# Eleven gathered weight groups on new dates, and the end of the layers in a new order

## The chip, the core and the metric

The kernel runs on one core of a Trainium2 chip. A core has engines that run side by side, each through its own list of instructions in order: TensorE (PE, matrix products, with its weight loads as PEld), VectorE (DVE), ScalarE (ACT) and GpSimd (POOL). SyncE (SP) issues most of the transfers. The engines wait for one another through semaphores alone. The metric is the device time of one execution in microseconds (us); lower is better.

## What is computed

One sequence of 2048 tokens of width 512 goes through a small network, is added to its own input and normalised, goes through a gated feed-forward block, and is added and normalised again:

```python
x = layernorm(x + attn(x))     # attn: 512 -> 64, four layers, 64 -> 512
x = layernorm(x + ffn(x))

# attn, each of its four layers, h is (2048, 64)
y = silu(layernorm(h)); y = conv_over_the_sequence(y); h = h + y * scl
y = silu(layernorm(h) @ w1.T + b1) @ w2.T + b2;        h = h + y

# ffn: the weights are rows of one codebook of 8192 x 8 numbers
Wg, Wu = codebook[idx_gate], codebook[idx_up]     # (1376, 512) each
Wd = codebook[idx_down]                           # (512, 1376)
ffn(x) = (silu(x @ Wg.T) * (x @ Wu.T)) @ Wd.T
```

So the feed-forward weights must first be looked up, eight numbers at a time, and that look-up is most of this kernel.

## The kernel before, in words

**Two ways to look a weight up.** The 1376 inner rows are cut into ten tiles of 128 and a rest of 96. A tile has two *units*, gate (even) and up (odd), 22 in all, and a unit is built of 16 *quads* in four turns of four. For a quad, SP spreads a row of split indices over all partitions (`bc`, a transfer of 256 KB in memory traffic, line 303), DVE turns it into a comparison matrix (`one_hots`, four instructions, line 1067), PE multiplies it with the codebook (`candidates`, eight matmuls, line 658), DVE picks the right rows (`choose`, line 1085), and after each fourth quad PE adds the four results into the unit's bank (`add_up`, line 703). The second way is a gather by POOL: 16 indirect DMAs bring one turn of a unit, which saves four quads (`gather_up`, line 387). The units with a gathered turn are listed in `POOLED`: all ten odd ones and the even ones of the tiles in `BOTH`. Before, that makes twelve groups and 304 quads. PE turns a gathered group into place with 16 small matmuls (`turn_up`, line 720).

**The down weights** are gathered by POOL alone (`gather_down`, line 398), in four quarters a tile, 16 DMAs in a quarter (12 in the rest tile).

**POOL's order.** POOL has one list: the quarters of all tiles in turn, 44 of them, and `UP_AFTER` says ahead of which quarter each up group stands. An up group waits until the unit of the group two places before has been added up (two buffers); the first quarter of tile k waits until PE has turned the down weights of tile k-3 (three buffers). Everything behind a waiting gather waits too.

**The stages.** First a setup. Then the layers: 16 items (four layers, four chunks of 512 tokens), with the quads of the first two units and four more between them. Then the layers' end: the last items finish, and 16 tiles of 128 tokens are each projected (`project`), added to x, measured, scaled (`normalize` on ACT), turned (`turn_x1`, four transposes on PE) and split into two parts (`keep_x1` on ACT, `keep_lo` on DVE). Then the feed-forward stages k = 0 to 9, which work on tile k (`hidden`, and `down` in the odd ones) while the quads of tile k+1 are looked up, 28 quads to a stage (24 in stage 4, whose even unit is pooled too), four quads ahead of the unit's border. Then the rest tile and the output.

In stage k the odd unit of tile k+1 is added up at quad 25 of 28, so an up group that waits for it starts three quads ahead of the stage's end.

Of the kernel before, what the change touches and what calls it, by code (L numbers as in the profile page):

```python
# [10 lines left out]
ALU = mybir.AluOpType  # L11
# [14 lines left out]
def build(nc, a, out):  # L26
# [6 lines left out]
    NC = T // C  # L33
# [14 lines left out]

    BOTH = (0, 5)
    POOLED = sorted([2 * k + 1 for k in range(FULL)] + [2 * k for k in BOTH])  # L50
    UP_AFTER = (0, 0, 4, 7, 13, 17, 20, 24, 25, 26, 30, 33)

# [57 lines left out]
    def quads_in(t):  # L110

        slots = AHEAD_QUADS - EARLY
        return range(EARLY + -(-t * slots // ITEMS), EARLY + -(-(t + 1) * slots // ITEMS))

    def states_through(t):
# [49 lines left out]
    with ctx:  # L165
# [251 lines left out]
        def _(act):  # L417
# [13 lines left out]
            def root(dst, src):  # L431
                return act.activation(dst, src, ACT.Abs_reciprocal_sqrt, bias=eps[0:dst.shape[0], :])
# [134 lines left out]


            root1(ITEMS)
            root2(ITEMS - 2)  # L570
            square2(ITEMS - 1)
            silus(ITEMS - 2)
            square1(ITEMS + 1)
            root1(ITEMS + 1)
            root2(ITEMS - 1)
            for n in range(NT + 2):
                if n == 2:
                    silus(ITEMS - 1)
                    square1(ITEMS + 2)
                if n == 4:  # L580
                    root1(ITEMS + 2)
                if n == 5:
                    square1(ITEMS + 3)
                if n == 7:
                    root1(ITEMS + 3)
                if n >= 2:
                    keep_x1(n - 2)
                if 1 <= n <= NT:
                    normalize(n - 1, n, "x1_made")
                if n < NT:  # L590
                    act.wait_ge(s["aggregated"], n + 1)
                    root(rstd[:, n:n + 1], mv[:, n, 1:2]).then_inc(s["rstd_made"], 1)

# [62 lines left out]
        def _(pe):  # L656
# [197 lines left out]
            def mixed(i):  # L854
                pe.wait_ge(s["damped"], i + 1)
                if i:
                    pe.wait_ge(s["h_mid"], i)
                if i >= 2:
                    pe.wait_ge(s["h_made"], min(ITEMS - NC + 1, i - 1))
                mm(bank[0][:, :], mix[:, i // NC, :], d).then_inc(s["mixed"], 1)  # L860

            def variance1(i):
                pe.wait_ge(s["sq1_made"], i + 1)
                if i >= 3:
                    pe.wait_ge(s["ff_made"], min(ITEMS, i - 2))
# [11 lines left out]
            def back(i):  # L877
                pe.wait_ge(s["ff_made"], i + 1)
                pe.wait_ge(s["h_mid"], i + 2 if i < ITEMS - 3 else ITEMS)
                if i:  # L880
# [5 lines left out]
            def spread(i):  # L886
                pe.wait_ge(s["normed2"], i + 1)
                pe.wait_ge(s["rs1_made"], min(ITEMS + 2, i + 3))
                pe.wait_ge(s["rs2_made"], i + 1)
# [82 lines left out]
            for n in range(1, NT + 1):  # L972
                if n == 3:
                    variance1(ITEMS + 2)
                    back(ITEMS - 1)
                if n == 6:
                    variance1(ITEMS + 3)
                if n + 1 < NT:
                    project(n + 1)
                if n == 1:  # L980
                    spread(ITEMS - 1)
                if n in AHEAD_STEPS:
                    hidden(0, P, 0, n - AHEAD_STEPS[0], len(AHEAD_STEPS))
                turn_x1(n - 1)

# [47 lines left out]
        def _(v):  # L1033
# [263 lines left out]
            for t in range(ITEMS):  # L1297
# [32 lines left out]
                if c:  # L1330
# [3 lines left out]
                                     ).then_inc(s["scanned"], 1)  # L1334

            damp(ITEMS - 1)
            for b in range(2):

                v.memset(hn[b][D:D + 1, :], 1.0)
            norm_last(0)  # L1340
            norm2(ITEMS - 2)
            add_mixed(ITEMS - 1)
            add_back(ITEMS - 3)
            for n in range(NT + 2):
                if n == 1:
                    norm2(ITEMS - 1)
                    add_back(ITEMS - 2)
                if n == 2:
                    norm_last(1)
                if n == 4:  # L1350
                    add_back(ITEMS - 1)
                if n == 5:
# [6 lines left out]
                if 1 <= n <= NT:  # L1359
# [4 lines left out]
                if n >= 2:  # L1364
                    keep_lo(n - 2)
                if n < NT:
# [93 lines left out]
```

## Time and profile before

| | us |
|---|---|
| median of 3 runs | 2121.69 (2121.16 to 2126.09) |
| the profiled execution, its own time | 2117.34 |
| its span, first to last instruction | 2115.6 |
| PE, DVE, POOL, ACT busy in the span | 1287.4, 995.4, 875.0, 259.8 |

The profile is one execution of the program on the chip. Its page gives the busy share of each engine in 40 equal slices of the span (a digit is tenths). Other views give the waits (who waited for what, in total, how often, longest), the windows (how long each engine was busy in a stretch, and how many instructions it ran there) and the groups of instructions by line. "remote" and "issue" as the end of a wait mean that the profile shows no instruction that ended it.

### The profile page before, as it was taken

The page shows a single profiled execution, that of the slowest core. Times are in us where ns is not written, and L with a number is a line of the kernel's source. Part 1 is how long each engine was busy: PE and PEld are TensorE (multiplying, and loading weights), DVE is VectorE, ACT ScalarE, POOL GpSimd, SP SyncE. Part 2 cuts the span into 40 slices and gives each one's busy share as a digit, 9 for nine tenths or more (in the row PEclk, how much of TensorE's full clock was granted, in tenths as well). Part 3 has the DMA queues.
Part 4 walks back from the last instruction along what each step waited for, and adds up shares of the span by engine and source line. Part 5 has one row for each costly group of instructions (what it writes and reads, how often), then busy time and mean ns, then how long its engine had stood idle before and what let it go on. Part 6 is the DMA issues. An engine that isn't in the chain of part 4 may idle for free.

```text
span 2115.6 us, 16819 instructions
## 1 busy us (share of the span) xinstructions
PE 1287.4 (61%) x5595; PEld 884.9 (42%) x5595; DVE 995.4 (47%) x2158; ACT 259.8 (12%) x393; POOL 875.0 (41%) x895
## 2 busy tenths in 40 slices
PE   1127996128950982882595881593594212599998
PEld 1014442005640761660373560372372100477786
DVE  0028896117830760760473560372382000478875
ACT  0002786013000000000000000000000000000013
POOL 6730487752076037047205557307317777000000
PEclk6568999559985995895797985797697555699999
DMA  7002121001220221221121221121131111123222
GB/s 144 4 7 47 43 47 19 3 2 42 86 43 8 64 58 14 71 67 13 42 60 38 63 67 9 38 64 28 37 85 28 8 13 8 35 60 92 76 53 80
DMA packets 96972, 93.59 MB, mean 44 GB/s; under 512 B 53549, under 2 KB 57909, under 8 KB 96886
## 3 DMA queue, kind: packets, MB, share of 16 engines
q1 hardware_dynamic: 64692, 83.86, 14.2%
q0 software_dynamic: 28160, 3.66, 4.7%
q10 hardware_dynamic: 4034, 4.98, 0.8%
q8 instruction: 46, 0.75, 0.2%
q14 instruction: 40, 0.33, 0.1%
HBM read 87.53 MB, written 4.90 MB: 44 GB/s over the span
## 4 chain that ended last, share of the span: by engine, by line
PE 48%; another core or an unknown queue 32%; issue 12%; DVE 7%; ACT 1%; DMA 0%; DVEq 0%; SPq 0%; ACTq 0%
PE cand L658 25%; PE bank L658 22%; DVE one_hot L1067 4%; DVE chosen L1085 1%; PE cand L838 1%; DVE work L1043 1%; DMA work<-in_L_ffn_idx_up 0%; ACT xt L446 0%; DVE work L1333 0%; DVE x L1043 0%; ACT x L510 0%; DVE h L1287 0%; DVE prod L1043 0%; DVE act_lo L1043 0%
## 5 line engine op out<-in xcount | busy, mean ns | idle before, releaser
L658 PE MATMUL cand<-one_hot,book 128*128 128x512 f32 (+1 forms) x2432 | 669.2, 420 | 469.6 <-DVE one_hot L1067 245.9
L1067 DVE TENSOR_SCALAR one_hot<-bc,low_of 128x512 fp32r<-128x512 uint16 (+1 forms) x1216 | 503.3, 478 | 598.7 <-remote 449.1
L405 POOL DMA_INDIRECT stage_down<-in_L_ffn_codebook,idx_down x688 | 673.0, 978 | 260.9 <-issue 209.5
L658 PEld LDWEIGHTS cand<-one_hot,book 128*128 128x128 f32 x2432 | 475.8, 201 | 667.5 <-issue 285.3
L394 POOL DMA_INDIRECT stage_up<-in_L_ffn_codebook,idx_up x192 | 200.0, 1042 | 664.4 <-PE bank L658 602.5
L1085 DVE SCALAR_TENSOR_TENSOR chosen<-bc,high_of,cand 128x512 f32<-128x512 uint16 (+1 forms) x304 | 221.8, 730 | 149.1 <-remote 102.0
L658 PE MATMUL bank<-x1t_hi,w 128*128 128x512 f32 (+1 forms) x704 | 249.7, 410 | 32.6 <-issue 32.4
L658 PEld LDWEIGHTS bank<-x1t_hi,w 128*128 128x128 f32 (+1 forms) x704 | 136.3, 194 | 72.9 <-issue 42.7
L658 PE MATMUL bank<-x1t_lo,w 128*128 128x512 f32 (+1 forms) x352 | 141.8, 403 | 15.9 <-issue 15.8
L658 PE MATMUL bank<-chosen,adder 128*32 128x512 f32 (+1 forms) x608 | 99.4, 610 | 54.9 <-issue 54.9
L603 ACT ACTIVATE prod<-bank 128x512 f32<-128x512 f32 (+1 forms) x44 | 26.3, 599 | 738.2 <-remote 423.9
L610 ACT ACTIVATE act_hi<-prod 128x512 fp32r<-128x512 f32 x40 | 25.4, 634 | 604.5 <-DVE prod L1043 515.8
L658 PE MATMUL bank<-wd,act_hi 128*128 128x512 f32 x272 | 84.5, 392 | 3.1 <-DVE x L1043 3.1
L658 PEld LDWEIGHTS bank<-x1t_lo,w 128*128 128x128 f32 (+1 forms) x352 | 68.2, 194 | 30.7 <-issue 16.0
L1043 DVE TENSOR_TENSOR x<-x,bank 128x512 f32<-128x512 f32 x76 | 52.0, 684 | 52.9 <-PE bank L658 28.6
L838 PE MATMUL cand<-ident,x 128*128 128x128 f32 x64 | 14.0, 358 | 98.0 <-issue 75.3
L658 PEld LDWEIGHTS bank<-wd,act_hi 128*128 128x128 f32 x272 | 50.7, 188 | 15.6 <-DVE x L1043 4.8
L838 PEld LDWEIGHTS cand<-ident,x 128*128 128x128 f32 x64 | 9.3, 179 | 110.6 <-issue 82.7
L658 PE MATMUL bank<-wd,act_lo 128*128 128x512 f32 x136 | 53.2, 391 | 0.0
L658 PEld LDWEIGHTS bank<-chosen,adder 128*32 128x32 f32 x608 | 15.4, 109 | 90.1 <-issue 87.5
L658 PE MATMUL bank<-xt,wint 128*128 128x512 f32 x32 | 16.7, 671 | 43.7 <-DVE cols L1043 41.2
L1114 DVE COPY cols<-bank 128x48 f32<-128x48 f32 x1 | 0.2, 209 | 88.1 <-remote 88.1
(182 smaller groups left out, 837.6 us busy)
## 6 DMA issues: line engine op xcount, KB each, us to landing
bc<-index_parts SPq DMA_DIRECT2D x272, 256.0 KB
stage_down<-in_L_ffn_codebook,idx_down POOLq DMA_INDIRECT x688
bc<-index_parts_rest SPq DMA_DIRECT2D x32, 192.0 KB
x<-in_L_attn_x ACTq DMA_DIRECT2D x4, 1024.0 KB, 5.9
out_x<-x SPq DMA_DIRECT2D x16, 256.0 KB, 2.0
stage_up<-in_L_ffn_codebook,idx_up POOLq DMA_INDIRECT x192
index_parts<-parts_t SPq DMA_DIRECT2D x20, 32.0 KB, 1.9
w_in<-in_L_attn_W ACTq DMA_DIRECT2D x2, 256.0 KB
```

The lines of the kernel that those rows point to most:

```text
L394: pool.indirect_dma_start(stage_up[n % UPS][:, j * CS:(j + 1) * CS], None, a["L0_ffn_codebook"], bass.IndirectOffsetOnAxis(ap=idx_up[:, pl ...
L405: pool.indirect_dma_start(stage_down[k % RING][:, q, j * CS:(j + 1) * CS], None, a["L0_ffn_codebook"], bass.IndirectOffsetOnAxis(ap=idx_do ...
L603: act.activation(prod[0:n, c % 2, :], bank[0][0:n, :], ACT.Silu).then_inc(s["gate_silu"], 1)
L610: act.activation(act_of(k)[0][0:n, c * C:(c + 1) * C], prod[0:n, c % 2, :], ACT.Copy).then_inc(s["act_hi_made"], 1)
L658: return pe.matmul(dst, lhs, rhs, start=start, stop=stop)
L838: done = pe.transpose(turned_x1[tile % 2][:, k * P:(k + 1) * P], x[:, tile, k * P:(k + 1) * P], ident[:, :])
L1043: return v.tensor_tensor(o, x0, x1, op)
L1067: done = v.tensor_scalar(one_hot[quad % 2][:, q, 0:nw], bc[quad % BCS][:, 0:nw], low_of[:, q:q + 1], None, ALU.is_equal)
L1085: v.scalar_tensor_tensor(chosen[quad % CHOSEN][:, 0:nw], bc[quad % BCS][:, nw:2 * nw], high_of[:, 0:1], cand[cand_of(quad)][:, 0:nw], ALU. ...
L1114: v.tensor_copy(cols[:, :, 0:PER_LAYER], bank[2][:, 0:NL].rearrange("p (l k) -> p l k", l=L))
```

## The change

It does three things.

**One group fewer, on other dates.** The even unit of tile 5 is no longer gathered, so there are eleven groups, and its turn is looked up by four more quads (308 in all; stage 4 has 28 quads too). The nine later groups stand each ahead of the first quarter of a tile (parts 4, 8, 12 to 36) instead of at 4, 7, 13, 17, 20, 24, 25, 26, 30, 33.

**The layers' end in another order.** Before, a loop over the 16 tiles begins at once, and the last items stand inside it. Now the projections of tiles 0 to 4 and the last items are written out by hand on PE, ACT and DVE: tiles 0 to 2 are opened (projected, added, measured) between items 13 and 14, their three roots follow in one run, the first two tiles are scaled after the last `silus`, and a table load is written out there.

**A lag.** In steps 5 to 8 the turning and splitting run behind and catch up two tiles a step (`turned_in`, `split_in`, `scaled_in`); from step 9 on the loop is what it was. Waits in `mixed`, `variance1`, `back` and `spread` are fitted to the new order.

```diff
-    BOTH = (0, 5)
+    BOTH = (0,)
     POOLED = sorted([2 * k + 1 for k in range(FULL)] + [2 * k for k in BOTH])
-    UP_AFTER = (0, 0, 4, 7, 13, 17, 20, 24, 25, 26, 30, 33)
+    UP_AFTER = (0, 0, 4, 8, 12, 16, 20, 24, 28, 32, 36)
...
+    def turned_in(n):
+        return {5: (1,), 6: (2, 3), 7: (4, 5), 8: (6, 7)}.get(n, (n - 1,))
+    def split_in(n):
+        return {5: (0,), 6: (1,), 7: (2, 3), 8: (4, 5), 9: (6, 7)}.get(n, (n - 2,))
+    def scaled_in(n):
+        return {5: (3,), 6: (4, 5)}.get(n, (n - 1,))
...
@@ ScalarE @@
+            root2(ITEMS - 2)
             root1(ITEMS)
-            root2(ITEMS - 2)
-            square2(ITEMS - 1)
-            silus(ITEMS - 2)
             square1(ITEMS + 1)
             root1(ITEMS + 1)
+            silus(ITEMS - 2)
+            square2(ITEMS - 1)
             root2(ITEMS - 1)
-            for n in range(NT + 2):
-                if n == 2:
-                    silus(ITEMS - 1)
-                    square1(ITEMS + 2)
...
+            for n in range(3):
+                tile_root(n)
+            square1(ITEMS + 2)
+            silus(ITEMS - 1)
+            act.preload_act_table(ACT.Abs_reciprocal_sqrt)
+            normalize(0, 1, "x1_made")
+            normalize(1, 2, "x1_made")
+            root1(ITEMS + 2)
+            tile_root(3)
+            normalize(2, 3, "x1_made")
+            tile_root(4)
+            square1(ITEMS + 3)
+            for n in range(5, NT + 2):
+                if n == 6:
                     root1(ITEMS + 3)
+                for t in split_in(n):
+                    keep_x1(t)
+                if n <= NT:
+                    for t in scaled_in(n):
+                        normalize(t, t + 1, "x1_made")
                 if n < NT:
+                    tile_root(n)
...
@@ TensorE @@
+            back(ITEMS - 3)
             variance1(ITEMS)
             variance2(ITEMS - 2)
             mixed(ITEMS - 1)
-            back(ITEMS - 3)
+            variance1(ITEMS + 1)
             project(0)
             spread(ITEMS - 2)
             project(1)
-            variance1(ITEMS + 1)
+            project(2)
+            back(ITEMS - 2)
             variance2(ITEMS - 1)
-            back(ITEMS - 2)
-            for n in range(1, NT + 1):
-                if n == 3:
-                    variance1(ITEMS + 2)
-                    back(ITEMS - 1)
+            project(3)
+            spread(ITEMS - 1)
+            project(4)
+            back(ITEMS - 1)
+            variance1(ITEMS + 2)
+            turn_x1(0)
+            project(5)
+            for n in range(5, NT + 1):
                 if n == 6:
                     variance1(ITEMS + 3)
                 if n + 1 < NT:
                     project(n + 1)
-                if n == 1:
-                    spread(ITEMS - 1)
                 if n in AHEAD_STEPS:
                     hidden(0, P, 0, n - AHEAD_STEPS[0], len(AHEAD_STEPS))
-                turn_x1(n - 1)
+                for t in turned_in(n):
+                    turn_x1(t)
...
@@ VectorE @@
+            def open_tile(n):
+                v.wait_ge(s["attn_out"], n + 1)
+                tt(x[:, n, :], x[:, n, :], projected[n % 2][:, :], ALU.add).then_inc(s["x_added"], 1)
+                v.wait_ge(s["x_added"], n + 1)
+                measure(n, n)
+                aggregate(n, n)
             damp(ITEMS - 1)
+            add_back(ITEMS - 3)
...
+            norm2(ITEMS - 2)
             norm_last(0)
-            norm2(ITEMS - 2)
             add_mixed(ITEMS - 1)
-            add_back(ITEMS - 3)
-            for n in range(NT + 2):
...
+            open_tile(0)
+            norm_last(1)
+            open_tile(1)
+            open_tile(2)
+            add_back(ITEMS - 2)
+            norm2(ITEMS - 1)
+            for n in range(3):
+                make_shift(n, 1, n + 1)
+            open_tile(3)
+            open_tile(4)
+            add_back(ITEMS - 1)
+            for n in range(5, NT + 2):
...
```

## Rows read from the trace of the kernel before

**Rows 1.** The page: span, and busy tenths of three engines in 40 slices

```profile
span 2115.6 us, 16819 instructions
...
PE   1127996128950982882595881593594212599998
...
DVE  0028896117830760760473560372382000478875
...
POOL 6730487752076037047205557307317777000000
```

**Rows 2.** Waits: who waited, for what, us in total, times, longest

```profile
POOL stage_up L394 <- PE bank L658: 602.5, 9, 108.4
...
DVE one_hot L1067 <- remote: 449.1, 30, 34.1
...
PE cand L658 <- issue: 223.7, 26, 39.8
```

**Rows 3.** Windows: stretch, length, busy (instructions) of PE, PEld, DVE, ACT, POOL, clock, DMA

```profile
1600.00:1801.00 201.00, 37.66 (x84) 19.04 (x82) 14.02 (x28) 1.83 (x3) 152.53 (x160) 0.57 0.11 11
1905.50:1975.10 69.60, 69.60 (x325) 51.87 (x325) 59.65 (x129) 4.90 (x8) 0.00 (x0) 1.00 0.31 87
```

**Rows 4.** Timeline of PE inside the last gather run: start, length, what [idle before]

```profile
1654.72 0.59 PE L658 MATMUL bank<-x1t_lo,w 128*128 128x512 f32 x1 [2.21 <-issue]
1657.52 0.59 PE L658 MATMUL bank<-x1t_hi,w 128*128 128x512 f32 x1 [2.21 <-issue]
```

**Rows 5.** Windows, line 1067 alone (four a quad): nine gather runs, one quiet stretch

```profile
511.80:534.70 22.90, 7.03 (x17) 0.93 0.34 68
580.60:693.80 113.20, 15.65 (x36) 0.67 0.16 27
765.90:854.70 88.80, 10.34 (x24) 0.69 0.15 24
919.20:1033.50 114.30, 13.78 (x32) 0.64 0.14 22
1110.30:1155.70 45.40, 6.88 (x16) 0.77 0.17 32
1180.70:1227.50 46.80, 11.96 (x29) 0.77 0.24 48
1241.00:1354.50 113.50, 17.17 (x41) 0.68 0.17 27
1424.70:1514.20 89.50, 10.42 (x25) 0.69 0.15 24
1578.30:1825.60 247.30, 19.14 (x44) 0.60 0.13 16
...
1905.50:1975.10 69.60, 39.40 (x96) 1.00 0.31 87
```

**Rows 6.** Groups of PE: quads' matmuls in the quiet stretch; turned groups, whole span

```profile
L658 PE MATMUL cand<-one_hot,book 128*128 128x512 f32 (+1 forms) x192 | 48.3, 393 | 0.0
...
L658 PE MATMUL bank<-chosen,adder 128*32 128x512 f32 x48 | 6.4, 605 | 0.0
...
L658 PE MATMUL bank<-ident,stage_up 128*8 128x128 f32 x384 | 12.7, 273 | 0.0
```

**Rows 7.** Windows, all engines as in rows 3, at the layers' end

```profile
340.00:356.00 16.00, 12.40 (x34) 4.38 (x34) 9.63 (x18) 9.92 (x15) 12.34 (x13) 1.00 0.09 3
356.00:461.00 105.00, 21.72 (x40) 8.39 (x38) 13.40 (x30) 13.62 (x23) 79.05 (x84) 0.53 0.08 4
...
470.00:498.00 28.00, 22.83 (x86) 14.30 (x86) 19.92 (x47) 16.64 (x30) 0.00 (x0) 0.78 0.00 1
```

**Rows 8.** Windows, line 838 alone (transposes, four a tile): PE, PEld

```profile
356.00:461.00 105.00, 5.58 (x20) 3.58 (x20) 0.53 0.08 4
...
470.00:498.00 28.00, 7.77 (x40) 5.32 (x40) 0.78 0.00 1
```

**Rows 9.** Groups of POOL, 236.8 to 340 us and 356 to 461 us: busy, mean ns

```profile
L405 POOL DMA_INDIRECT stage_down<-in_L_ffn_codebook,idx_down x48 | 63.0, 1312 | 14.6 <-issue 14.6
...
L405 POOL DMA_INDIRECT stage_down<-in_L_ffn_codebook,idx_down x80 | 75.7, 946 | 24.4 <-issue 24.4
```

More of the change, by code:

```diff
@@ L566, in _, with tile_root @@
                     kept += 1
+            def tile_root(n):
+                act.wait_ge(s["aggregated"], n + 1)
+                root(rstd[:, n:n + 1], mv[:, n, 1:2]).then_inc(s["rstd_made"], 1)
+            root2(ITEMS - 2)
             root1(ITEMS)
-            root2(ITEMS - 2)
-            square2(ITEMS - 1)
-            silus(ITEMS - 2)
             square1(ITEMS + 1)
             root1(ITEMS + 1)
+            silus(ITEMS - 2)
+            square2(ITEMS - 1)
             root2(ITEMS - 1)
-            for n in range(NT + 2):
-                if n == 2:
-                    silus(ITEMS - 1)
-                    square1(ITEMS + 2)
[L580 to L584, printed above, removed]
-                    root1(ITEMS + 3)
[L586 to L589, printed above, removed]
+            for n in range(3):
[12 more added lines that the diff above has]
+                if n == 6:
+                    root1(ITEMS + 3)
+                for t in split_in(n):
[3 more added lines that the diff above has]
+                        normalize(t, t + 1, "x1_made")
                 if n < NT:
-                    act.wait_ge(s["aggregated"], n + 1)
-                    root(rstd[:, n:n + 1], mv[:, n, 1:2]).then_inc(s["rstd_made"], 1)
+                    tile_root(n)
             def down_hi(k, n):
@@ L858, in mixed @@
                 if i >= 2:
-                    pe.wait_ge(s["h_made"], min(ITEMS - NC + 1, i - 1))
+                    pe.wait_ge(s["h_made"], i - 1)
                 mm(bank[0][:, :], mix[:, i // NC, :], d).then_inc(s["mixed"], 1)
@@ L864, in variance1 @@
                 if i >= 3:
-                    pe.wait_ge(s["ff_made"], min(ITEMS, i - 2))
+                    pe.wait_ge(s["ff_made"], i - 2 if i <= ITEMS else i - 3 if i == ITEMS + 1 else ITEMS)
                 if i > ITEMS:
@@ L878, in back @@
                 pe.wait_ge(s["ff_made"], i + 1)
-                pe.wait_ge(s["h_mid"], i + 2 if i < ITEMS - 3 else ITEMS)
+                pe.wait_ge(s["h_mid"], min(ITEMS, i + 2))
                 if i:
@@ L887, in spread @@
                 pe.wait_ge(s["normed2"], i + 1)
-                pe.wait_ge(s["rs1_made"], min(ITEMS + 2, i + 3))
+                pe.wait_ge(s["rs1_made"], i + 3 if i < ITEMS - 2 else ITEMS + 2)
                 pe.wait_ge(s["rs2_made"], i + 1)
@@ L1334, in _ @@
                                      ).then_inc(s["scanned"], 1)
+            def open_tile(n):
[4 more added lines that the diff above has]
+                aggregate(n, n)
             damp(ITEMS - 1)
+            add_back(ITEMS - 3)
             for b in range(2):
                 v.memset(hn[b][D:D + 1, :], 1.0)
+            norm2(ITEMS - 2)
             norm_last(0)
-            norm2(ITEMS - 2)
             add_mixed(ITEMS - 1)
-            add_back(ITEMS - 3)
-            for n in range(NT + 2):
[L1345 to L1352, printed above, removed]
+            open_tile(0)
[10 more added lines that the diff above has]
+            for n in range(5, NT + 2):
+                if n == 6:
                     norm_last(2)
@@ L1358, in _ @@
                     tt(x[:, n, :], x[:, n, :], projected[n % 2][:, :], ALU.add).then_inc(s["x_added"], 1)
-                if 1 <= n <= NT:
+                if n == 5:
+                    make_shift(3, 1, 4)
+                if n <= NT:
                     make_shift(n - 1, 1, n)
@@ L1363, in _ @@
                     measure(n, n)
-                if n >= 2:
-                    keep_lo(n - 2)
+                for t in split_in(n):
+                    keep_lo(t)
                 if n < NT:
```

## The prediction

> **What bounds the kernel now.** I read the page's slices first, then the waits, then windows, and only then single instructions. In the slices the reader is to see that POOL's digits and those of PE and DVE are complementary: where POOL shows 5 to 7, PE and DVE show 1 to 3, and where POOL shows 0, PE shows 8 or 9 [rows 1]. No engine is full on average, and that average hides two states.
>
> The quiet state: from 1905.5 to 1975.1 us POOL does nothing, PE is busy 69.60 of 69.60 us, and 96 instructions of line 1067 are 24 quads, so a quad takes 69.6 / 24 = 2.90 us, bound by PE [rows 3, 5]. PE and PEld run 650 instructions there, one per 0.11 us.
>
> The gather state: from 1600 to 1801 us POOL runs 160 gathers without a pause, and PE and PEld together run 166 instructions in 201 us, one per 1.2 us [rows 3]. The timeline shows it bare: two matmuls 2.80 us apart, "issue" ahead of each, so no instruction released them [rows 4]. The DVE waits in the list are the same thing seen from the other side: 449.1 us for a transfer of `bc` that SP had not issued, and 223.7 us of "issue" on PE [rows 2]. DMA engines are no reason: they are 0.11 busy there and 0.31 in the quiet state [rows 3]. So while POOL gathers at full pace, every other engine's list creeps. Whatever the cause, this price is what the change has to be read against. POOL itself has time to spare: it waits 602.5 us for units to be added up [rows 2].
>
> **The runs of gathers, and their price.** POOL's waits cut its list into runs. From the dates before, the nine after the layers hold 16, 80, 64, 80, 32, 32, 80, 64 and 176 gathers (a group is 16, a quarter 16 or 12). Each row of line 1067 spans one run until quads flow again; length minus quads times 2.90 us is what it costs [rows 5]: 10.6 (22.9 less 4.25 quads), 87.1 (9 quads), 71.4 (6), 91.1 (8), 33.8 (4), 25.8 (7.25), 83.8 (10.25), 71.4 (6.25) and 215.4 (11). The sum is 690 us, a third of the kernel. A run's first gathers are cheap (the run of 16 costs 0.66 us each, the long one 1.22), since the creeping needs a while to set in.
>
> **Dates.** After the change each group waits for the unit two groups back, and that is the odd unit added up at the end of stages 0 to 6; behind each stand all 64 gathers of one tile, at the last also the 48 of the rest tile, whose buffer PE frees six quads later. So there are seven runs: six of 80 and one of 128. 608 gathers replace 624; the 16 saved would be worth 16 x 1.2 = 19 us, but two cheap runs, the 16 at 511.8 and the 32 at 1180.7, vanish as runs, and their 32 quarter gathers move into long runs, where they cost full price. I price the new runs in two ways. (a) All runs of 80 cost alike, 87.3 (mean of 87.1, 91.1, 83.8), and that of 128 lies on the line to 176: slope (215.4 - 87.3) / 96 = 1.33, so 151.3. Sum 6 x 87.3 + 151.3 = 675: a gain of 15. (b) Each run keeps the price of the one at the same place and each gather added or taken costs 1.2 (between 1.0 from 64 to 80, 1.18 from 32 to 64, and 1.33): 87.1, 71.4 + 19.2, 91.1, 33.8 + 57.6, 83.8, 71.4 + 19.2, 215.4 - 57.6, sum 692; at 1.33 it is 699. The ends are -15 and +9. I take -4, between (a) and the middle of (b).
>
> **Four quads more.** They stand in stage 4, between gather runs, where PE is full. A quad's eight matmuls take 48.3 / 24 = 2.01 us and its share of adding up 6.4 / 24 = 0.27 [rows 6]: 4 x 2.28 = 9.1 us. Sixteen turning matmuls go with the group, 12.7 / 12 = 1.1 us [rows 6]. Net +8. SP's four transfers and DVE's 20 instructions ride under PE (DVE is busy 59.65 of 69.60 [rows 3]); if that cover were gone they would cost the difference to a whole quad, 4 x (2.90 - 2.28) = 2.5. The group's 16 DMAs are in the count of gathers above.
>
> **The layers' end.** POOL's run there is the same before and after: two groups and eight quarters, 160 gathers from 236.8 us on; moving a group by one quarter inside it changes no wait. Until 340 us its gathers take 1312 ns, from 356 on 946 [rows 9], and from 356 to 461 PE and PEld get 78 instructions in 105 us, 1.35 us each [rows 7]: five tiles turned [rows 8]. Then ten more are turned in the 28 us from 470 to 498 [rows 8]. So the stage ends when POOL is done (461), plus what is left then. The new order has the same instructions on PE, and in the creeping stretch PE takes them one per 1.35 us whether or not another engine is ready. What the order can move is how far PE is at 356. Before, it is through the turning of tile 0; after, I count the same four items' matmuls and five projections, with the first turning just behind: 4 instructions less to 12 more, a third of a tile less to one tile more (a tile is 12 in PE's list). At 28 / 10 = 2.8 us a tile that is +1 to -3. The tail after 461 may lose some of its cross waits to the lag: PE is busy 22.83 of 28.00 us [rows 7], so at most 5. I take -2, bounds +2 and -8. The table loads are as many as before, a switch to silu and back for each of the last two items. DVE's new waits: `open_tile` 1 to 4 stand ahead of `add_back` and, if a projection is late, hold the last items, and PE's `back` and ACT's squares with them; the same creep bounds that.
>
> A page of the Trainium skill weighs on one point. From 340 to 356 DVE is busy only 9.63 of 16 us [rows 7], and POOL reaches its full pace there; before 340, beside the layers' items, each gather takes 0.37 us more [rows 9]. If the new openings kept DVE between them as the layers did, the creep would start later. The Trainium skill, SBUF — State Buffer, section "Who interferes with whom", says that a DVE instruction with at most one SBUF input and outside its two-port modes does not contend with GpSimd. By that rule the openings (x plus a PSUM bank, statistics of x, a PSUM bank less its rounded copy) hold nothing back, and the creep starts as before. No row here shows openings against gathers for long. The same section says that PE never waits on anyone, which the 2.80 us steps [rows 4] speak against; the measurement decides.
>
> **Sum.** -4 (runs) + 8 (quads) - 2 (layers' end) = +2 us on the profiled execution's 2117.34, of which 2115.6 is span. The median of the runs lies 4.35 above it, so the forecast is 2121.69 + 2 = 2124 us. About 0.3% (6.4 us) can be told from no change here, and this can't. Its own range from the bounds is -15 (runs -15, quads +8, layers' end -8) to +21 (runs +9, quads +8 and 2.5 if the cover is gone, layers' end +2): 2107 to 2143.
>
> **Rivals.** *The creep starts later at the layers' end (faster).* The openings keep DVE and PE moving past 356, tiles go at 2.8 us, and the stage is over before POOL is: then up to the 28 us behind 470 goes [rows 7]. For it: DVE's gap between 340 and 356 is what the new order fills. Against: quads keep DVE nearly full too (59.65 of 69.60 us [rows 3]), and no later run of 80 let more than 10.25 of them through [rows 5]. With 20 of the 28 gained: 2104 us. It decides if the first 16 full-pace gathers after 340 are stretched past some 370 us.
>
> *Short runs were the cheap ones (slower).* Removing the runs at 511.8 and 1180.7 removes two starts, and the start is what POOL gives away; at 1.33 us a gather in the runs of 80 that replace those of 64 and 32, the runs cost +9, the quads +8, and with stage 4's run losing its 24-quad stage (83.8 becomes 91.1) +7 more, nothing gained at the layers' end: +24, 2146 us. For it: 33.8 and 25.8 for the runs of 32 against 87 for 80. Against: 16 gathers fewer. It decides if the added gathers cost above 1.25 us each.
>
> *The dates bring nothing to the point where they stand.* If the price went by gathers alone, 690 x 608 / 624 = 673: -18 + 8 - 2 = -12, 2110 us; the cheap first 16 of a run speak against it [rows 5].
>
> **Chances.** Forecast 0.50 (of it faster 0.08, same 0.25, slower 0.17), later creep 0.16 (all but 0.01 faster), short runs 0.25 (0.21 slower, 0.04 same), price by gathers 0.09 (0.06 faster, 0.03 same). Together: faster by over 0.3% 0.29, same 0.33, slower 0.38. The likeliest case is no measurable difference, while "slower" holds more of the chance than either neighbour since two cases feed it. The range for 8 in 10: 2102 to 2146.
>
> **What would show it.** Right: seven runs of gathers after the layers, at the ends of stages 0 to 6, each 85 to 93 us in cost and the last 145 to 160; stage 4 longer by 8 to 9 us; five or six tiles turned at POOL's pause near 461. Wrong: PE running at its quiet pace beyond 370 us (the first rival); runs of 80 costing under 80 or over 97; a new wait of PE for down weights, because a tile's quarters now start a stage later; or the creep gone from runs whose gathers stand otherwise.

## The result, and the profile after

The kernel after takes **2147.9 us** (median; 2147.06 to 2148.95) where the kernel before takes 2121.66: ratio **1.0122**, 95% interval 1.0109 to 1.0135. The forecast was 2124; the change is slower by 1.2%, and the time lies above the range of 2102 to 2146. The profiled execution after took 2144.51 us, its span 2142.8, 27.2 us longer than the span before.

The page of the kernel after, the lines that answer to [rows 1]:

```profile
span 2142.8 us, 16856 instructions
...
PE   2037996229932952882594298179329621599998
...
DVE  0028995128812730660472075057118400478875
...
POOL 6730487740274067047207605711750677100000
```

The digits of POOL and of PE and DVE are as complementary as before, but POOL's gathers now stand in seven blocks behind the layers, where [rows 5] has nine, small ones among them. The waits (us in total, times, longest) answer to [rows 2]: POOL waits longer for units (706.0 for 602.5), DVE's wait for transfers is much the same (430.4 for 449.1), and PE's "issue" ahead of the quads' matmuls grew (296.6 for 223.7).

```profile
POOL stage_up L406 <- PE bank L679: 706.0, 8, 113.0
...
PE cand L679 <- issue: 296.6, 29, 31.2
```

The two states stand as in [rows 3]. Windows of the kernel after (columns as there): inside the last run PE and PEld run 107 instructions in 130 us, one per 1.2 us; where POOL rests, 617 in 69.6 us.

```profile
1690.00:1820.00 130.00, 24.00 (x53) 13.27 (x54) 11.41 (x23) 1.82 (x3) 98.61 (x104) 0.54 0.11 11
1917.80:1987.40 69.60, 68.32 (x310) 49.82 (x307) 56.65 (x120) 4.86 (x8) 0.00 (x0) 1.00 0.28 81
```

The timeline of PE inside that run has the same steps as [rows 4], matmuls of 0.59 us with 2.2 us of "issue" ahead of each; one of them:

```profile
1735.55 0.59 PE L679 MATMUL bank<-x1t_hi,w 128*128 128x512 f32 x1 [2.22 <-issue]
```

The seven runs, by the windows of the one-hot line alone (1067 before, 1092 now; four instructions a quad), each from POOL's first gather until quads flow, as in [rows 5]:

```profile
571.90:685.10 113.20, 15.66 (x37) 0.63 0.16 27
757.80:868.90 111.10, 10.46 (x24) 0.64 0.13 20
933.20:1047.30 114.10, 13.97 (x33) 0.65 0.14 22
1124.30:1238.10 113.80, 11.90 (x29) 0.63 0.13 19
1299.50:1413.70 114.20, 13.90 (x32) 0.63 0.15 21
1491.80:1601.00 109.20, 10.37 (x25) 0.66 0.15 20
1666.70:1844.20 177.50, 15.56 (x37) 0.60 0.13 18
```

Length less quads times 2.90 us gives 86.4, 93.7, 90.2, 92.8, 91.0, 91.1 and 150.7, in sum 695.8 (unrounded) against 690.3 of [rows 5]. They let 217 / 4 = 54 quads through; the nine runs before let 264 / 4 = 66.

To see where the 27.2 us came from, the same stretches of quads are laid side by side. First six stretches of the kernel before, cut at the starts of the same quads, then the same six of the kernel after (line 1067 or 1092 alone):

```profile
762.00:858.40 96.40, 13.68 (x32) 0.70 0.15 25
1106.40:1164.90 58.50, 13.55 (x32) 0.77 0.17 39
1164.90:1237.60 72.70, 26.97 (x64) 0.84 0.27 61
1237.60:1369.60 132.00, 27.21 (x65) 0.72 0.19 35
1420.80:1528.30 107.50, 20.39 (x48) 0.71 0.17 33
1575.10:1834.00 258.90, 25.84 (x60) 0.61 0.13 18
```

```profile
753.90:872.70 118.80, 13.81 (x33) 0.65 0.13 21
1120.40:1238.10 117.70, 13.55 (x33) 0.64 0.13 21
1238.10:1296.30 58.20, 33.51 (x81) 0.96 0.31 92
1296.30:1436.10 139.80, 27.25 (x64) 0.67 0.18 33
1487.80:1616.90 129.10, 20.37 (x48) 0.68 0.16 28
1663.50:1860.40 196.90, 25.60 (x61) 0.63 0.14 23
```

Row by row: a run of 64 became one of 80, +22.4. A run of 32 became one of 80, +59.2. The rest of stage 4 lost its run of 32 and got four quads, -14.5. The run of 80 behind it, +7.8. The other 64 became 80, +21.6. The last run of 176 became 128, -62.0. The run of 16 ahead of them all is gone, -8.5 (72.5 us for 23 quads before, 64.0 after). The sum is +26.0, and what lies between adds 1.2.

The layers' end is over when it was before. Windows of all engines as in [rows 7], then of the transposes alone (line 859 now) as in [rows 8], then POOL's group as in [rows 9]:

```profile
340.00:356.00 16.00, 14.29 (x26) 4.38 (x24) 8.96 (x16) 6.82 (x9) 12.26 (x13) 0.79 0.08 3
356.00:461.00 105.00, 21.14 (x42) 8.04 (x42) 12.64 (x28) 14.44 (x25) 77.99 (x82) 0.55 0.09 4
```

```profile
356.00:461.00 105.00, 4.49 (x20) 3.19 (x20) 0.55 0.09 4
461.00:498.00 37.00, 8.56 (x44) 6.17 (x44) 0.72 0.00 0
```

```profile
L417 POOL DMA_INDIRECT stage_down<-in_L_ffn_codebook,idx_down x66 | 62.7, 950 | 20.1 <-issue 20.1
```

84 instructions of PE and PEld in the 105 us (78 before), again five tiles turned in them, POOL's gathers at 950 ns (946 before). But before, a tile had been turned ahead of 356 us already (four transposes; none now), so at 461 us five tiles are turned and not six. From 340 to 356 us PE and PEld run 50 instructions, 68 before [rows 7]. The tail makes the tile up: 44 transposes behind 461 us for 40, and the last one starts at 495.9 us (496.1 before).

### The profile page after: what moved, and what is told of

Same layout as the page of the kernel before. It is cut to its first block, busy times and chain, and to the rows that moved or that the text cites. A ratio compares the mean times of both kernels' runs of the same rounds, so it can differ in the third digit from the quotient of the medians.

```text
span 2142.8 us, 16856 instructions
## 1 busy us (share of the span) xinstructions
PE 1311.6 (61%) x5603; PEld 895.5 (42%) x5603; DVE 1004.8 (47%) x2177; ACT 258.8 (12%) x393; POOL 855.8 (40%) x879
## 3 DMA queue, kind: packets, MB, share of 16 engines
q0 software_dynamic: 27648, 3.59, 4.4%
## 4 chain that ended last, share of the span: by engine, by line
PE 44%; another core or an unknown queue 43%; DVE 6%; issue 5%; ACT 2%; DMA 0%; DVEq 0%; SPq 0%; ACTq 0%
PE cand L679 23%; PE bank L679 21%; DVE one_hot L1092 3%; DVE chosen L1110 1%; DVE work L1068 0%; PE cand L859 0%; ACT x L522 0%; DMA work<-in_L_ffn_idx_up 0%; ACT xt L458 0%; DVE h L1312 0%; ACT x1t_hi L526 0%; DVE work L1358 0%; DVE prod L1068 0%; DVE x L1068 0%
## 5 line engine op out<-in xcount | busy, mean ns | idle before, releaser
L679 PE MATMUL cand<-one_hot,book 128*128 128x512 f32 (+1 forms) x2464 | 679.7, 420 | 468.8 <-issue 296.6
L1092 DVE TENSOR_SCALAR one_hot<-bc,low_of 128x512 fp32r<-128x512 uint16 (+1 forms) x1232 | 509.7, 478 | 598.7 <-remote 430.4
L679 PEld LDWEIGHTS cand<-one_hot,book 128*128 128x128 f32 x2464 | 482.0, 201 | 671.0 <-issue 363.3
L406 POOL DMA_INDIRECT stage_up<-in_L_ffn_codebook,idx_up x176 | 182.2, 1035 | 762.7 <-PE bank L679 706.0
L679 PE MATMUL bank<-x1t_hi,w 128*128 128x512 f32 (+1 forms) x704 | 256.0, 417 | 42.0 <-issue 41.7
L1139 DVE COPY cols<-bank 128x48 f32<-128x48 f32 x1 | 0.2, 208 | 93.2 <-remote 93.2
L679 PE MATMUL bank<-work,w2t 128*128 128x512 f32 x64 | 34.4, 664 | 12.6 <-issue 11.8
```

The source lines that it names most:

```text
L406: pool.indirect_dma_start(stage_up[n % UPS][:, j * CS:(j + 1) * CS], None, a["L0_ffn_codebook"], bass.IndirectOffsetOnAxis(ap=idx_up[:, pl ...
L679: return pe.matmul(dst, lhs, rhs, start=start, stop=stop)
L1092: done = v.tensor_scalar(one_hot[quad % 2][:, q, 0:nw], bc[quad % BCS][:, 0:nw], low_of[:, q:q + 1], None, ALU.is_equal)
L1139: v.tensor_copy(cols[:, :, 0:PER_LAYER], bank[2][:, 0:NL].rearrange("p (l k) -> p l k", l=L))
```

## Experiments

**The parts apart.** Theory after the traces: dates and quads carry the whole loss, the layers' end nothing. Three kernels: the new layers' end alone (the kernel after with the old constants), the dates alone (the kernel before with the new constants), and four quads alone.

```diff
 # end_alone: the kernel after, with
-    BOTH = (0,)
+    BOTH = (0, 5)
-    UP_AFTER = (0, 0, 4, 8, 12, 16, 20, 24, 28, 32, 36)
+    UP_AFTER = (0, 0, 4, 7, 13, 17, 20, 24, 25, 26, 30, 33)
```

> The kernel before with the new layers' end alone (old dates, twelve groups). Theory from the two traces: the layers' end ends with POOL's run of 160 gathers either way, so 0 us, between -1 and +1; PE and PEld 75 to 85 instructions from 356 to 461. Rival, the prediction's step: -2 us. Rival, the new order gains and the dates take it back: -8 or more.

Measured: ratio to before 0.9994 (0.9969 to 1.0019). No gain of the new order can be told here; by the interval a gain of 8 us is excluded, one of 2 is not.

```diff
 # dates_alone: the kernel before, with
-    BOTH = (0, 5)
+    BOTH = (0,)
-    UP_AFTER = (0, 0, 4, 7, 13, 17, 20, 24, 25, 26, 30, 33)
+    UP_AFTER = (0, 0, 4, 8, 12, 16, 20, 24, 28, 32, 36)
```

> The kernel before with eleven groups and the new dates alone (old layers' end). Theory: all of the loss is here, +27 us, of which the runs of gathers are +13 and the four more quads +12. Rival, the prediction's step (runs -4, quads +8): +4. Rival, the layers' end and the dates meet (the stage after the layers starts otherwise): +15 or less here, and the two parts don't add up to the whole.

Measured: 1.0138 (1.0086 to 1.0191), the whole change being 1.0122. The dates and the quads that come with them hold the loss, as far as these intervals tell: the layers' end has at most 4 us of it.

```diff
 # quads_alone: the kernel before, with
-        return range(1, TURNS) if unit in POOLED else range(TURNS)
+        return range(1, TURNS) if unit in POOLED and unit != 10 else range(TURNS)
```

> The kernel before with its twelve groups and dates as they were, but the even unit of tile 5 reads its first turn by quads as well (this counts that turn twice, so this part of the output is left wrong): four quads more, POOL's list untouched. Theory, a quad costs its whole 2.9 to 3.0 us: +12. Rival, the prediction's step (PE's eight matmuls and the share of adding up, 2.28 us each): +9, or +8 net of turning. Rival, the four quads also make the run of 80 at the end of this stage dearer (7.8 us more in the kernel after): +20.

Measured: 1.0042 (1.0021 to 1.0063), that is +4 to +13 us. In its trace the stretch of stage 4 with its two runs takes 214.9 us, in the kernel before 204.7 (first line before, then with the quads; one-hot line alone): +10.2.

```profile
1164.90:1369.60 204.70, 54.18 (x129) 0.76 0.22 44
```

```profile
1168.40:1383.30 214.90, 60.63 (x145) 0.78 0.20 47
```

This fits the +8 and +9, doesn't exclude the +12, and speaks against +20: the quads don't make the next run dearer.

**What a run costs.** The theory of the prediction is that gathers at full pace make the others creep (their lists move at one instruction per 1.2 us, as in the window above), and that a run's first ones are nearly free. If so, the same gathers in shorter pieces, or slower, must cost less.

```diff
 # spread4: the kernel after; called ahead of each gather, counting from the first one behind the layers
+            def pace():
+                i = paced[0]
+                paced[0] += 1
+                if i >= 0 and i % 4 == 0:
+                    run = min(6, i // 80)
+                    start = quads_of(run + 1)[0] - 2
+                    length = 50 if run == 6 else len(quads_of(run + 1))
+                    count = 128 if run == 6 else 80
+                    pool.wait_ge(s["candidates"], start + (i - 80 * run) * length // count)
```

> The kernel after, its 608 gathers behind the layers not in seven runs but four at a time, spread evenly over the quads of the following stage (POOL waits ahead of every fourth gather for a quad's candidates); nothing else is changed. Theory, the price comes from gathers back to back (the first 13 to 20 of a run are nearly free): the seven runs' 703 us fall to 100 to 250 us, so the kernel takes 1550 to 1750 us. Rival, each gather has its price wherever it stands (0.66 us each as in the run of 16): 400 us, 1850 us. Rival, 1.2 us each: 2150 us, no change.

Measured: ratio to before 0.798 (0.792 to 0.804), about 1694 us. The same 608 gathers cost some 450 us less when POOL must wait for the quads. Neither price per gather, 0.66 or 1.2 us wherever it stands, fits.

```diff
 # split40: in place of the last lines of pace() above
+                run = min(6, i // 80)
+                if i >= 0 and i != 80 * run and (i - 80 * run) % 40 == 0:
+                    pool.wait_ge(s["candidates"], quads_of(run + 1)[0] - 2 + (i - 80 * run) // 40 * 14)
```

> The kernel after with each of its seven runs of 80 and 128 gathers cut into pieces of 40 (the later pieces wait for a quad half a stage on). Theory, the first gathers of a run are nearly free and the rest cost 1.2 to 1.4 us each: a piece of 40 costs about 41 us (on the line from 10.6 at 16 and 26 to 34 at 32 to 71 at 64), 15 pieces about 620 us for 703, so some 2065 us. Rival, a price per gather: no change, 2148. Rival, every new start brings its own tail of creeping: slower, 2180 or more.

Measured: 2023.7 us, 0.948 (0.939 to 0.957). Two pieces of 40, by the windows of the one-hot line:

```profile
569.20:621.00 51.80, 10.03 (x24) 0.75 0.19 34
648.00:705.00 57.00, 8.39 (x21) 0.78 0.17 31
```

They cost 51.8 - 6 x 2.90 = 34 and 57.0 - 5.25 x 2.90 = 42 us, against about 91 for an uncut run of 80. New starts are cheap and bring no dear tail; the kernel takes 6.3% less than the kernel after (0.948 / 1.0122), where 3.9% were expected.

```diff
 # spread2: the kernel spread4, with
-                if i >= 0 and i % 4 == 0:
+                if i >= 0 and i % 2 == 0:
```

> The gathers two at a time instead of four, spread over the same quads. Theory, POOL held by the quads' progress is a brake on the creep, and a finer one leaves less of it: 1620 to 1680 us for the 1677 to 1709 of four at a time. Rival, the rest of the creep comes from the mean pace (80 gathers in a stage of 28 quads): the same as four at a time within 1%.

Measured: 1648.2 us, 0.771 (0.765 to 0.778), better than four at a time. The quads' own progress, as a brake on POOL, leaves less creep the finer it is.

Is it the waiting for quads that helps, or only the pace? The next kernel waits for no quad; POOL only does a little work ahead of each gather.

```diff
 # breath: the kernel after; called ahead of each gather, at work for the 608 behind the layers
+        spare = sb("spare", [P, 256])
+            def breathe():
+                if issued[0] >= 0:
+                    pool.wait_ge(s["breathed"], issued[0])
+                    pool.memset(spare[:, :], 0.0).then_inc(s["breathed"], 1)
+                issued[0] += 1
```

> The kernel after with a small write of POOL ahead of each of the 608 gathers behind the layers, nothing else: the gathers stay in their seven runs and wait for no quad, but come 0.3 to 0.6 us later each, as they do beside the layers' DVE work. Theory, full pace is what makes the others creep: the creep goes or shrinks to a third, 1650 to 1850 us. Rival, what counts is how many gathers stand in a row, or that POOL must be held by the quads' own progress: the runs get longer and cost more, 2148 to 2350 us.

Measured: **1564 us, 0.733** (0.724 to 0.741), where 1650 to 1850 were expected. The page: PE stands at 8 and 9 beside POOL at 8. Then POOL's group of the writes (count, busy, mean ns), and a window of all engines over what is the first run of 80 in the kernel after:

```profile
PE   2012779992308999989999999998995996999928
...
POOL 6772007877750038888888888888888888888860
```

```profile
L406 POOL MEMSET spare<- 128x256 f32 x608 | 255.3, 420 | 112.8 <-issue 112.5
```

```profile
571.00:680.00 109.00, 106.50 (x507) 79.17 (x505) 93.88 (x169) 7.37 (x12) 97.54 (x142) 1.00 0.32 72
```

PE and PEld now run 1012 instructions in 109 us beside gathers without a pause. All 608 stand in one row of 944 us, one per 1.55 us where the kernel after issues one per 1.27. So a row of 608 at 1.55 us leaves the others free, and one of 80 at 1.27 stops them; whether the pace does it or the mere presence of a write and a wait between gathers, the next kernel shows.

How sharp is the bound? The same with a write of 32 columns:

```diff
 # breath32: the kernel breath, with
-        spare = sb("spare", [P, 256])
+        spare = sb("spare", [P, 32])
```

> As the kernel with POOL's small write ahead of each of the 608 gathers, but the write has 32 columns, not 256, so a gather comes about every 1.40 to 1.45 us (1.55 with 256 columns, 1.27 without). Theory, the creep has a threshold between 1.27 and 1.45, as beside the layers where gathers 1.31 to 1.45 us apart let the others flow: no creep, POOL's row of gathers ends earlier, 1470 to 1520 us. Rival, the price falls steadily with the pace: 1750 to 1950 us.

Measured: 2098.7 us, ratio to before 1.0004 (0.9972 to 1.0036); against the kernel after 1.2% better (1.0004 / 1.0122), no more. In the last run PE and PEld get 210 instructions in 150 us:

```profile
1656.00:1806.00 150.00, 43.18 (x105) 27.02 (x105) 17.78 (x37) 1.23 (x2) 119.29 (x216) 0.58 0.11 17
```

Both expectations missed, and the timeline of POOL (start, length, what) shows why: the short write stands in time that POOL let pass anyway, so the gathers still start 1.26 us apart, where the kernel after has 1.25 inside its runs.

```profile
588.04 0.95 POOL L429 DMA_INDIRECT stage_down<-in_L_ffn_codebook,idx_down  x1 [0.16 <-issue]
588.99 0.15 POOL L406 MEMSET spare<- 128x32 f32 x1
589.30 0.95 POOL L429 DMA_INDIRECT stage_down<-in_L_ffn_codebook,idx_down  x1 [0.16 <-issue]
```

Over its whole runs the mean is 1.36 to 1.40 us, mostly because in the creep POOL's own write is held up now and then (by 0.77 and 1.56 us at 619 and 621 us). So this kernel is no test of a pace of 1.4. What it does show is that a write and a wait between gathers are of no use as long as the pace stays full; spread2, which writes nothing, gained too. It is the pace.

**Are the dates bad by themselves?** The kernel before with the same write of 256 columns:

```diff
 # before_breath: the kernel before, ahead of each gather
+                    breathe()
```

> The kernel before (its dates, twelve groups, old layers' end) with the same small write of 256 columns ahead of each gather behind the layers. Theory, the dates cost only by way of the creep: without it the two kernels differ by the quads (12 us less here) and by 16 gathers more at 1.55 us where POOL is the bound (25 us more): 1550 to 1580 us, within 1.5% of the kernel after with the write. Rival, the dates before are better by themselves: 1535 us or less.

Measured: 1561.6 us, 0.743 (0.738 to 0.747); the kernel after with the write took 1564, and the two intervals overlap. Without the creep no difference between the two sets of dates can be told. More is not shown: with the write both kernels have one row of 608 gathers, from 570 to 1510 us here and from 569 to 1512 us there, so the dates no longer set when these gathers go.

**Layers and setup.** Two more kernels hold back the other 256 gathers too, and let POOL's first one wait for the first quad: spread_all by waits (for quads, and for projected tiles at the layers' end), breath_all by the write of 256 columns ahead of all 864.

```diff
 # spread_all: pace() counts from 0; its first 256 gathers, the rest as in spread4
+                if i < 32:
+                    pool.wait_ge(s["candidates"], 1 + i // 4)
+                elif i < 96:
+                    pool.wait_ge(s["candidates"], 9 + (i - 32) // 4)
+                elif i < 112:
+                    pool.wait_ge(s["candidates"], 25 + (i - 96) * 6 // 16)
+                elif i < 176:
+                    pool.wait_ge(s["attn_out"], 1 + (i - 112) // 4)
+                elif i < 256:
+                    pool.wait_ge(s["candidates"], 32 + (i - 176) * 24 // 80)
```

> As four at a time, and the 256 gathers of the setup and the layers are spread as well: none before the first quad, tile 0's over the layers' quads, tile 1's by the projected tiles of the layers' end, tile 2's over stage 0. Theory, setup (146 us to the first quad) and the layers' end (165 us) lose their creep too: first quad at 80 to 120 us, layers' end 60 to 100 us, the kernel at 1480 to 1600 us. Rival, the gathers now stand where POOL has no room (864 x 1.25 us = 1080 us) and quads wait for them: no gain on four at a time, 1680 or more.

Measured: 1583.6 us, 0.740 (0.733 to 0.747).

```diff
 # breath_all: the kernel breath, with
-            issued = [-256]
+            issued = [0]
+            pool.wait_ge(s["candidates"], 1)
             for part in range(TILES * KT + 1):
```

> The kernel after with the write of 256 columns ahead of all 864 gathers, and POOL's first gather waits for the first quad, so the setup has none. Theory, setup 27 us as in the kernel with all gathers spread, layers' end without creep, and POOL the bound: 864 x 1.55 = 1340 us from 27 us on and some 50 behind: 1400 to 1450 us. Rival, the setup's 96 gathers now delay tile 0 and the units of the layers, and quads wait: 1500 or more.

Measured: **1421.9 us, 0.676** (0.672 to 0.680). The setup's 96 gathers had held up the setup's other lists as well. In the kernel after, DVE waits 93.2 us there for its first columns; here 7.9, and its first one-hot starts at 27.82 us (waits of the kernel after, then of this one):

```profile
DVE cols L1139 <- remote: 93.2, 1, 93.2
```

```profile
PE bank L968 <- DMA stage_down<-in_L_ffn_codebook,idx_down: 133.1, 7, 35.8
...
DVE cols L1152 <- PE bank L800: 7.9, 1, 7.9
```

The same waits name the new bound: PE stands 133.1 us for down weights that POOL has not gathered yet. A shorter write would bring them sooner:

```diff
 # breath_all144: the kernel breath_all, with
-        spare = sb("spare", [P, 256])
+        spare = sb("spare", [P, 144])
```

> As the kernel with the write ahead of all 864 gathers, but the write has 144 columns, so a gather comes every 1.45 to 1.48 us, between the 1.38 that still crept and the 1.55 that did not. Theory, the bound is below 1.45: POOL's row ends 60 to 90 us earlier and PE's seven waits for down weights (133 us) shrink to 50 to 80: 1335 to 1375 us. Rival, the bound lies between 1.47 and 1.55: creep is back in the stages, 1500 to 1900 us.

Measured: 1628.0 us, 0.773 (0.770 to 0.776): the creep is back, but late. Windows of all engines over two rows of 160 gathers, 1.43 and 1.44 us each in the mean, both cut in two:

```profile
602.50:760.00 157.50, 139.27 (x622) 99.64 (x622) 118.45 (x224) 9.15 (x15) 139.83 (x217) 0.96 0.30 72
760.00:830.00 70.00, 39.85 (x134) 27.07 (x132) 23.74 (x43) 2.46 (x4) 61.60 (x103) 0.77 0.14 30
866.40:1030.00 163.60, 160.55 (x756) 118.01 (x754) 139.32 (x267) 11.61 (x19) 145.47 (x223) 1.00 0.34 81
1030.00:1095.00 65.00, 23.71 (x74) 16.03 (x74) 13.54 (x25) 1.23 (x2) 57.25 (x96) 0.70 0.12 20
```

Behind the cuts PE falls to a half and a quarter of its rate (134 matmuls in 70 us for 622 in 157.5; 74 in 65 for 756 in 163.6). In the second row nothing creeps until some 110 gathers are out; in the first PE thins out earlier, from 720 us on, some 80 gathers in (50 matmuls in the 20 us from 720, 106 in the 20 from 680), and a row of 80 ahead of the two, at 1.45, does so after some 55. So rows at a mean of 1.43 to 1.45 us creep late, those at 1.55 not at all, and the bound lies between them.

**Two things that the creep hid**: what the new order at the layers' end is worth, and what a quad costs. First the kernel before with the new dates and breath_all's write, so the old layers' end:

```diff
 # breath_all_old_end: the kernel dates_alone, with breath_all's edit
+            issued = [0]
+            pool.wait_ge(s["candidates"], 1)
+                    breathe()
```

> The kernel before with the new dates and the write of 256 columns ahead of all 864 gathers, first gather behind the first quad, but with the layers' end as it was before; against the same with the new end (1421.9 us, layers' end 60 us from the last quad ahead of it to the next). Theory, the new order is worth something only where nothing creeps: without it the layers' end takes 65 to 75 us; the time is 1422 to 1437, less of the 5 to 15 where POOL is the bound behind it. Rival, the order is worth nothing by itself: 58 to 62 us there, 1422 within 0.3%.

Measured: 1423.5 us, 0.679 (0.678 to 0.681); with the new end 1421.9, 0.676 (0.672 to 0.680). From the last quad ahead of the layers' end to the next, all engines: old order (66.5 us), then new (60.0); new again in the last kernel below, it takes 63.6.

```profile
218.80:285.30 66.50, 53.53 (x177) 25.11 (x174) 48.98 (x108) 47.20 (x77) 59.07 (x91) 0.92 0.08 8
```

```profile
217.30:277.30 60.00, 51.76 (x175) 25.12 (x172) 49.38 (x108) 46.18 (x77) 53.23 (x83) 0.95 0.08 8
```

So the order is worth 3 to 6 us in these traces, where nothing creeps, and the whole kernels can't be told apart; that POOL, the bound behind it, takes the gain back is the likely reason, not a shown one. Then the same with four groups fewer (64 gathers fewer, 16 quads more):

```diff
 # breath_all_seven: the kernel breath_all, with
-    POOLED = sorted([2 * k + 1 for k in range(FULL)] + [2 * k for k in BOTH])
+    POOLED = sorted([2 * k + 1 for k in range(FULL) if k not in (2, 4, 6, 8)] + [2 * k for k in BOTH])
-    UP_AFTER = (0, 0, 4, 8, 12, 16, 20, 24, 28, 32, 36)
+    UP_AFTER = (0, 0, 4, 12, 20, 28, 36)
```

> The kernel with the write ahead of all gathers, with four gathered groups fewer (those of the odd units of tiles 2, 4, 6 and 8): 64 gathers fewer and 16 quads more. Theory, POOL was the bound (PE waits 133 us in seven turns of down weights): POOL's row ends 64 x 1.55 = 99 us earlier, a quad costs its whole 2.9 to 3.0 us where nothing creeps, 47 us, and the waits go: 1335 to 1375 us. Rival, a quad costs the 2.28 us of the prediction: PE's time grows by 36 us only. Rival, POOL is not the bound: 47 us slower, 1469.

Measured: **1333.5 us, 0.637** (0.635 to 0.638), which beats both kernels by more than a third. Its waits for down weights are 27.9 us, and its page shows PE at 9 nearly throughout:

```profile
PE   7859998889999999999999999999979999999948
```

The price of a quad where nothing creeps: the same two stages with 56 quads (breath) and with 60 (this kernel), one-hot lines alone.

```profile
766.90:961.60 194.70, 117.07 (x225) 1.00 0.32 79
```

```profile
558.50:760.10 201.60, 124.61 (x241) 1.00 0.33 82
```

Both are the same two stages, and PE is busy for some 99% of them. Four quads and a group less make +6.9 us; the rival with 2.28 us a quad was nearer than the whole 2.9.

## Why the prediction went wrong

**The reading held.** Two states, PE bound at the quiet pace, everything creeping beside gathers at full pace: all experiments rest on it and none speaks against it. Seven runs came at the ends of stages 0 to 6, six of 80 and one of 128. Of the signs, one run cost 93.7 where 85 to 93 were given, and stage 4 got shorter (-14.5), not longer, as a run of 32 left it along with the coming of the quads.

**The step that failed is the runs' term, "I take -4".** By the prediction's own measure the runs came to 695.8 - 690.3 = +5.5. Estimate (a), that all runs of 80 cost alike at 87.3, was the wrong one: six cost 90.9 on average, since its 87.3 was pulled down by one run of [rows 5] at 83.8 that let 10.25 quads through. Estimate (b) holds the +5.5. (Its upper end is miscounted: with 1.33 us in every place, for added and taken gathers alike, the terms add up to 696.5 and not 699, so (b) is +2 to +6, and the upper end of the range and the second rival stand 2.5 us too high.) The value was put between the two though they had different signs and (b) was the one that compared a run with the run at its own place.

**The measure itself was short.** Each run was credited with 2.90 us a quad. That price is that of one stretch late in the kernel; two whole stages in a row without creep, with their other work, take 194.7 us for 56 quads (the windows of breath above), 3.48 each. The runs after let 12 quads fewer through than those before, and with the work around them those are now paid at some 3.48: by this estimate another 12 x 0.58 = +7 us. The slope "between 1.0 from 64 to 80" had the same flaw: the runs of 64 stood at ends of odd stages, the runs of 80 at ends of even ones. At its own place, a gather added to a run cost 22.4 / 16 = 1.40, 59.2 / 48 = 1.23 and 21.6 / 16 = 1.35 us, one taken from the last run 62.0 / 48 = 1.29: about POOL's full pace of 1.27, as little else gets on in the creep.

**So the second rival took place**: short runs were the cheap ones. It was to decide above 1.25 us a gather, which two of the three added prices passed, and gave 2146. That this is so near is in part luck. Its three terms were +9 for the runs, +8 for the quads and +7 for stage 4's run; the runs' was miscounted (+6) and measured +5.5, and the +7 of the quads that moved out of the runs was in no term. Stage 4's +7 is there (+7.8), but not for the reason given: with the quads alone the stretch with that run gained only 10.2, the quads' own price. Why the run after it let two quads fewer through stays open; it is within what runs of equal length differ by (86.4 to 93.7).

**Four quads, +8**: 4 to 13 by the ratio of the kernel that has them alone, 10.2 in its trace, 6.9 where nothing creeps. The step's size holds within that.

**Layers' end, -2**: 0, within its bounds. The reason given holds in part: POOL's run ends it (458.9 us after, 460.4 before). But the order put PE back where the prediction hoped to move it forward, with five tiles turned by then where six were before; the tail gave that tile back. The first rival didn't come: from 356 us on PE creeps as before. POOL's 13 gathers from 340 to 356 take 12.26 us beside three openings, 943 ns each, as at full pace (12.34 before [rows 7], where three tiles are opened too). The rule of the Trainium skill that was weighed there (SBUF — State Buffer, "Who interferes with whom") agrees with this: the openings hold no gather back. The same section of the Trainium skill says that PE never waits on anyone; that is said of these ports, and the prediction set the 2.80 us steps against it too soon: a matmul in the creep takes 0.59 us, at a granted clock of 0.54, and the 2.2 us lie ahead of it; nothing in the traces says that a port holds it there.

**Sum.** Runs +5.5 and some +7, quads 8 to 12, layers' end 0: 21 to 25 of the 27.2 us; the rest is not told apart.

## What to carry to other kernels

Where engines wait with nothing to wait for while GpSimd issues indirect DMAs back to back, slow the gathers before moving them: here 0.3 us more per gather took a quarter off the kernel, and neither of the two sets of dates came near. Look at the gathers' own steps then: a write too short to move them (1.26 us for 1.25) did next to nothing. Price a batch of work at its own place (same stage, same neighbours), and what it displaces at the price that it has where it goes. When two estimates of a term differ in sign, find out which one compares like with like; a value between them is none.

## What was not expected of the hardware

The bound is narrow: rows of gathers at a mean of 1.27 us creep after some 12 to 25 gathers, rows at 1.43 to 1.45 after some 55 to 110, and at 1.55 a row of 864 runs through. That looks like a store that fills by the difference between the pace and about 1.5 us, but nothing in the traces shows the store, and no run here says where it is or why it should hold up PE, SP, ACT and, in the kernel with the short write, POOL's own writes.

The Trainium skill (DMA: Bandwidth & Descriptors, "SWDGE vs HWDGE vs iDMA") says that GpSimd appends the descriptors of such DMAs to rings that the DMA engines drain. That the gathers pile up there, the trace speaks against. In the creep of the kernel after, from 1690 to 1820 us, the queue of the gathers moved 3298 packets while 104 gathers were issued (queue: packets, MB, share of 16 engines; then issues):

```profile
q0 software_dynamic: 3298, 0.43, 8.5%
...
stage_down<-in_L_ffn_codebook,idx_down POOLq DMA_INDIRECT x104
```

A gather has 32 packets (27648 in all for 864), so 104 make 3328, and the 30 missing are less than one gather. In that run each gather's first packet starts 1.6 to 2.1 us after the gather, from its first to its last. So the gathers' own transfers keep up; what the other lists wait for stays open. Every execution here was also recorded by the profiler; whether the creep is there without the recording, no run shows.

The breath has its own price: beside the write of 256 columns a one-hot of DVE takes 557 ns, 478 in the kernel after (means over all 1232), and still the kernel takes 27% less.
